# Layer 1 edge scores: where the per-head sums of three pairs of steps in four are formed

**Trace summary.** How to read it: one execution, slowest core, us unless ns; L and a number is a source line. 1 busy time by engine, 2 the same in 40 slices (tenths; PEclk the granted TensorE clock), 3 DMA queues, 4 the chain that set the end, 5 groups by cost and what they waited for, 6 DMA issues and landing times. The chain is left out here.

```text
span 6286.1 us, 70301 instructions
## 1 busy us (share of the span) xinstructions
PE 4512.7 (72%) x18094; PEld 3089.9 (49%) x18094; DVE 3404.9 (54%) x8258; ACT 1066.9 (17%) x2462; POOL 2712.7 (43%) x2773
## 2 busy tenths in 40 slices
PE   0499568868866877569649365888499998778643
PEld 0257433335753544234448244666367764555542
DVE  7337355550017888789711446888722235777622
ACT  0123100013212000011323110000033341111111
POOL 1557767740013666457430402777200007555233
PEclk9989765569987866589869786666599999888776
DMA  4100033340115998756222201444300004222333
GB/s 155 55 2 2 2 97 106 105 118 27 44 52 169 316 303 282 228 169 198 90 79 71 76 7 50 127 124 127 85 1 0 0 18 122 80 79 78 68 106 106
DMA packets 407841, 616.72 MB, mean 98 GB/s; under 512 B 76553, under 2 KB 304285, under 8 KB 407108
## 3 DMA queue, kind: packets, MB, share of 16 engines
q0 software_dynamic: 124448, 324.61, 18.3%
q1 hardware_dynamic: 279908, 284.99, 14.4%
q10 hardware_dynamic: 3154, 3.20, 0.2%
HBM read 475.70 MB, written 137.50 MB: 98 GB/s over the span
## 5 line engine op out<-in xcount | busy, mean ns | idle before, releaser
L837 POOL DMA_INDIRECT m_rows<-support,far_at x440 | 421.4, 958 | 1002.7 <-POOLq L97 738.5
L3883 POOL DMA_INDIRECT g_sp_rows<-h,src_at x440 | 452.0, 1027 | 395.6 <-POOLq L97 261.9
L3261 POOL DMA_INDIRECT g_sc_rows<-keyval,src_at x440 | 438.5, 997 | 342.2 <-DVE g1b_scores L3331 135.6
L847 PE MATMUL g_sums_bank<-g_sums_rows,g_sums_same 128*125 128x256 f32 x880 | 449.6, 623 | 112.7 <-DMA g_sums_rows<-h,far_at 49.1
L493 POOL DMA_INDIRECT records<-record,place_at x416 | 421.6, 1014 | 219.9 <-issue 125.1
L837 POOL DMA_INDIRECT g_sums_rows<-h,far_at x440 | 416.1, 946 | 149.7 <-issue 100.2
L3931 PE MATMUL g_sp_bank<-g_sp_rows,g_sp_same 128*125 128x264 f32 x880 | 427.8, 585 | 24.3 <-DVE g_sp_same L4003 23.4
L3280 PE MATMUL g_sc_pair<-g1q_parts,g_sc_near 125*128 x1320 | 310.3, 361 | 141.0 <-DVE g_sc_rows L3327 103.0
L847 PEld LDWEIGHTS g_sums_bank<-g_sums_rows,g_sums_same 128*125 128x125 f32 x880 | 201.7, 280 | 360.1 <-DVE g_sums_same L853 306.0
L847 PE MATMUL m_half<-m_rows,m_same 128*125 128x256 f32 x880 | 281.4, 423 | 58.8 <-DVE m_same L853 34.7
L879 DVE TENSOR_TENSOR g_total<-g_total,g_sums_bank 125x256 f32 x440 | 185.0, 420 | 228.8 <-PE g_sums_bank L847 224.2
(11 more groups left out here) (704 smaller groups left out, 9752.1 us busy)
## 6 DMA issues: line engine op xcount, KB each, us to landing
kept<-g_sc_rows SPq DMA_DIRECT2D x440, 128.0 KB
g_sp_rows<-kept SPq DMA_DIRECT2D x440, 128.0 KB
xnT<-sorted_rows SPq DMA_DIRECT2D x80, 256.0 KB, 2.9
answer_rows<-f_answer SPq DMA_DIRECT2D x64, 256.0 KB, 2.2
g_sc_local_in<-local_rows SPq DMA_DIRECT2D x55, 250.0 KB
g_sp_local_in<-local_rows SPq DMA_DIRECT2D x55, 250.0 KB
answer_rows<-zero SPq DMA_DIRECT2D x1, 9856.0 KB
sorted_rows<-zero SPq DMA_DIRECT2D x1, 8192.0 KB
```

Source lines behind the costliest of these rows:

```text
L837: nc.gpsimd.indirect_dma_start(self.rows[:, k, :], None, self.table, bass.IndirectOffsetOnAxis(ap=core.far_at[:, s:s + 1], axis=0)).then_i ...
L847: nc.tensor.matmul(self.halves[s % slots], self.same[:, s % self.RING, :], self.rows[:, s % self.SLOTS, :], start=True, stop=True).then_in ...
L3261: nc.gpsimd.indirect_dma_start(rows[:, k, :], None, table, bass.IndirectOffsetOnAxis(ap=core.src_at[:, s:s + 1], axis=0)).then_inc(gathere ...
L3883: nc.gpsimd.indirect_dma_start(self.rows[:, k, :], None, self.table, bass.IndirectOffsetOnAxis(ap=core.src_at[:, s:s + 1], axis=0)).then_i ...
```

**Old kernel.**

- median of three runs: 6289.86 us
- profiled execution, its own time: 6287.88 us
- its span: 6286.1 us
- mean granted TensorE clock (1.0 is 2.4 GHz): 0.794
- TensorE matmul busy: 4512.7 us (72%)
- VectorE busy: 3404.9 us (54%)
- GpSimd busy: 2712.7 us (43%)
- scalar engine busy: 1066.9 us (17%)
- last of the stage's 220 sums starts at: 2649.1 us (the first at 1981.5 us)

**Task.**

```python
# graph branch, HEADS = 4, 64 columns a head
mod_k = K[src] + 0.2 * rel[:, None, :]
scores = jnp.einsum('ehd,ehd->eh', Q[dst], mod_k) / D ** 0.5
...
x = x + _L1_gnn_ref(xn, ...) + _L1_mix_ref(xn[None], ...)[0]
```

**Modification.** The sums of pairs 0, 1, 2, 4, 5, 6, 8, ... (three in four) move from VectorE to the scalar engine, which forms each with eight activations of one step and one head (a copy of 128x64 onto itself whose sum over the columns goes to the score); every fourth pair stays with VectorE. The semaphore that frees a slot is counted on two engines accordingly. The scalar engine's program for the memory mixing, one run of instructions before, is cut into turns and stands between the sums, in the order in which TensorE and VectorE have theirs.

```diff
--- before.py
+++ after.py
@@ -3066,32 +3066,42 @@
                 pe.wait_ge(self.qkept, t + 1)
                 nc.tensor.matmul(self.banks[t % 2][:, 128:128 + P], self.context[:], self.qT[:, t % 2, :], start=True, stop=True).then_inc(self.read, 1)
 
-    def act_program(self, act):
+    def act_turn(self, act, turn):
         nc, H = self.core.nc, self.H
-        act.wait_ge(self.summed, 1)
-        nc.scalar.activation(self.root[:], self.total[:], ACT.Sqrt).then_inc(self.rooted, 1)
-        act.wait_ge(self.kshift, 1)
-        nc.scalar.activation(self.memk[:], self.memk[:], ACT.Exp).then_inc(self.mem_grown, 1)
-        for t in range(NT):
+        if turn == self.LENGTHS + NODE_LOOPS - 1:
+            act.wait_ge(self.summed, 1)
+            nc.scalar.activation(self.root[:], self.total[:], ACT.Sqrt).then_inc(self.rooted, 1)
+        if turn == self.SHIFT + 9:
+            act.wait_ge(self.kshift, 1)
+            nc.scalar.activation(self.memk[:], self.memk[:], ACT.Exp).then_inc(self.mem_grown, 1)
+        t = turn - self.CONTEXT
+        if 0 <= t < NT:
             act.wait_ge(self.shifted, t + 1)
             if t >= 2:
                 act.wait_ge(self.added, t - 1)
             nc.scalar.activation(self.kv[:, t % 2, H:2 * H], self.banks[0][0:P, H:2 * H], ACT.Copy, scale=self.inverse[:, t:t + 1]).then_inc(self.v_kept, 1)
             nc.scalar.activation(self.kv[:, t % 2, 0:H], self.kv[:, t % 2, 0:H], ACT.Exp).then_inc(self.kgrown, 1)
-        for o in range(NODE_LOOPS):
-            act.wait_ge(self.qshift, o + 1)
-            nc.scalar.activation(self.q, self.q, ACT.Exp).then_inc(self.qgrown, 1)
-            for t in range(o * BODY, (o + 1) * BODY):
-                act.wait_ge(self.turned, t + 1)
-                if t >= 2:
-                    act.wait_ge(self.read, t - 1)
-                nc.scalar.activation(self.qT[:, t % 2, :], self.banks[t % 2][:, 0:P], ACT.Copy).then_inc(self.qkept, 1)
-                act.wait_ge(self.read, t + 1)
-                if t >= 2:
-                    act.wait_ge(self.result, t - 1)
-                nc.scalar.activation(self.outT[:, t % 2, :], self.banks[t % 2][:, 128:128 + P], ACT.Copy).then_inc(self.okept, 1)
-            act.wait_ge(self.summed2, o + 1)
+        o, j = divmod(turn - self.READ, self.PERIOD)
+        if 1 <= o <= NODE_LOOPS and j == 0:
+            act.wait_ge(self.summed2, o)
             nc.scalar.activation(self.root2[:], self.total2[:], ACT.Sqrt).then_inc(self.rooted2, 1)
+        if 0 <= o < NODE_LOOPS:
+            if j == BODY + 3:
+                act.wait_ge(self.qshift, o + 1)
+                nc.scalar.activation(self.q, self.q, ACT.Exp).then_inc(self.qgrown, 1)
+            k, stage = divmod(j - 12, 2)
+            if 0 <= k < BODY:
+                t = o * BODY + k
+                if stage == 0:
+                    act.wait_ge(self.turned, t + 1)
+                    if t >= 2:
+                        act.wait_ge(self.read, t - 1)
+                    nc.scalar.activation(self.qT[:, t % 2, :], self.banks[t % 2][:, 0:P], ACT.Copy).then_inc(self.qkept, 1)
+                else:
+                    act.wait_ge(self.read, t + 1)
+                    if t >= 2:
+                        act.wait_ge(self.result, t - 1)
+                    nc.scalar.activation(self.outT[:, t % 2, :], self.banks[t % 2][:, 128:128 + P], ACT.Copy).then_inc(self.okept, 1)
 
     def dve_begin(self, v):
         nc = self.core.nc
@@ -3208,6 +3218,13 @@
     PAIRS = STEPS // 2
     PARTS = 3
     dim = D // heads
+
+    def pair_on_act(pair):
+        return pair % 4 != 3
+
+    def pairs_of_act(pair):
+        return sum(pair_on_act(p) for p in range(pair + 1))
+
     with Phase(nc, name) as ph:
         rows = ph.sb("rows", [W, SLOTS, 2 * D])
         local_in, kind_in = ph.sb("local_in", [P, 2, GROUP * W], BF16), ph.sb("kind_in", [64, 2, GROUP * W], BF16)
@@ -3217,7 +3234,7 @@
         stashed = [ph.sem(f"stashed{k}") for k in range(SLOTS)]
         marked = [ph.sem(f"marked{k}") for k in range(2)]
         const, scaled, near_set, which_set, chain_sem = (ph.sem(n) for n in ("const", "scaled", "near_set", "which_set", "chain"))
-        expanded, shifted, multiplied, scored = (ph.sem(n) for n in ("expanded", "shifted", "multiplied", "scored"))
+        expanded, shifted, multiplied, scored, act_scored = (ph.sem(n) for n in ("expanded", "shifted", "multiplied", "scored", "act_scored"))
         banks = [ph.ps_pair(f"pair{k}") for k in range(PAIR_BANKS)]
         mix = MemoryMix(core, ph)
         block = ph.block()
@@ -3249,14 +3266,27 @@
 
         @block.scalar
         def _(act):
-            mix.act_program(act)
+            for turn in range(PAIRS + 1):
+                if turn and pair_on_act(turn - 1):
+                    act.wait_ge(multiplied, turn)
+                    for s in (2 * turn - 2, 2 * turn - 1):
+                        for h in range(heads):
+                            product = rows[:, s % SLOTS, h * dim:(h + 1) * dim]
+                            ins = nc.scalar.activation(product, product, ACT.Copy, accum_out=scores[:, h, s:s + 1])
+                    ins.then_inc(act_scored, 1)
+                if turn < PAIRS:
+                    mix.act_turn(act, turn)
 
         @block.gpsimd
         def _(pool):
             for s in range(STEPS):
                 k = s % SLOTS
                 if s >= SLOTS:
-                    pool.wait_ge(scored, (s - SLOTS) // 2 + 1)
+                    pair = (s - SLOTS) // 2
+                    if pair_on_act(pair):
+                        pool.wait_ge(act_scored, pairs_of_act(pair))
+                    else:
+                        pool.wait_ge(scored, pair + 1 - pairs_of_act(pair))
                     pool.wait_ge(stashed[k], 16 * (s // SLOTS))
                 nc.gpsimd.indirect_dma_start(rows[:, k, :], None, table, bass.IndirectOffsetOnAxis(ap=core.src_at[:, s:s + 1], axis=0)).then_inc(gathered[k], 16)
 
@@ -3325,13 +3355,14 @@
                     pair = turn - 1
                     v.wait_ge(shifted, pair + 1)
                     nc.vector.tensor_tensor(keys(pair), keys(pair), banks[pair % PAIR_BANKS][:, :, 0:D], ALU.mult).then_inc(multiplied, 1)
-                if 2 <= turn:
+                if 2 <= turn and not pair_on_act(turn - 2):
                     pair = turn - 2
                     v.wait_ge(multiplied, pair + 1)
                     nc.vector.tensor_reduce(scores[:, :, 2 * pair:2 * pair + 2].rearrange("p h k -> p k h"), heads_of(keys(pair)), AX.X, ALU.add).then_inc(scored, 1)
                 if turn < PAIRS:
                     mix.dve_turn(v, turn)
-            v.wait_ge(scored, PAIRS)
+            v.wait_ge(scored, PAIRS - pairs_of_act(PAIRS - 1))
+            v.wait_ge(act_scored, pairs_of_act(PAIRS - 1))
 
 
 def segment_softmax(core, name, scores, factor, alpha, heads):
```

**Effect.** Run time stayed within half a per cent, up by 0.25%.

With the change the kernel took 6302.56 us (median of 29 runs, 6287.16 to 6309.05), against 6287.03 us before (29 runs beside them): a ratio of 1.0025 (95% interval 1.0019 to 1.0030), slower by 15.5 us. The profiled execution of after was one of its shortest, 6289.19 us (before 6287.88 us), so its whole span shows little of the difference; the stage in it does. From the first gather to the first matmul that turns the finished scores, it takes 698.8 us before (1952.7 to 2651.5) and 711.6 us after (1947.1 to 2658.7), 12.8 us more. The rest of the program, which the change leaves alone, was 11.5 us shorter in that one execution.

A forecast was written before the change was run, and what follows sets the result against it. It took nearly full DMA engines to bound the stage's first part and VectorE's order of work the second; gains of 9 and 23 us, less 5 us for TensorE's waits, gave 27 us: 6263 us, range 6228 to 6325 us.

The forecast's parts named there:

- The relief of VectorE, 32 us: In the stage of some 665 us, taking 165 of 220 sums off VectorE shortens the parts by 9 and 23 us.
- a rise of the DMA share: In the stage, DMA engines get fuller: 0.92 to 0.95 in the first part (9 us), 0.88 to 0.94 in the second (23 us).
- the two parts: The stage's first part, 190 gathers in 275 us, and second part, 226 gathers in 360 us.
- VectorE's 112 us: 165 sums of 0.678 us leave VectorE, about 58 us of it in the second part; not all comes back.
- The price of the sums: On the scalar engine, 2.1 to 3.7 us for a pair, 1.5 to 2.8 us averaged over four, plus 0.2 us mixing.
- the pace of the pairs: In the stage, a pair of steps takes 2.9 us in the first part and 3.2 us in the second.
- the way to the slower side: Sum with write-out costs 0.5 us; scalar engine, 3.2 us a turn, sets the pace: near 6330 us; slower by over 0.3%: 0.24.
- TensorE will sometimes wait for a kept tile; I take 5 us back: In the stage, the scalar engine's mixing now stands behind sums, so TensorE sometimes waits; 5 us off the gain.

**Why the prediction was wrong.**

The prediction was 6263 us, 27 us faster; measured were 15.5 us slower.

The main cause of the loss: the scalar engine's short mixing copies (about 0.25 to 0.35 us) stood behind a pair's eight sums (1.9 us), TensorE waited for them in the order of its program, and the next pairs' matmuls, and with them VectorE, came late. By the traces the 93 of 219 turns around such copies took 307.2 us where they had taken 270.2 us, 37 us more; the other 126 took 23.6 us less. With each turn's mixing copy issued ahead of the sums and nothing else changed, the kernel took 6272.7 us, ratio 0.9979 (0.9969 to 0.9989). With only the 59 of the 165 pairs moved whose sums stand just ahead of such a copy, it took 6327.2 us, ratio 1.0061 (1.0047 to 1.0075).

- **The relief of VectorE, 32 us, was about right.** With the 165 sums left out of both engines but for a copy of one column the kernel took 6255.2 us against 6287.6 us, 32.4 us less (23 to 42 by the interval); in its trace the stage was 25.6 us shorter. The prediction had it from a rise of the DMA share from 0.92 to 0.95 and from 0.88 to 0.94, worth 9 and 23 us. For the same pairs the share rose from 0.92 to 0.93 and from 0.87 to 0.91, and the two parts were 4 and 16 us shorter. So the way was right, and the sum of the two a little high. That VectorE's 112 us can't all come back, because gathers and stores must still be made, was right too: in that run VectorE waited 81.1 us for gathers.
- **The price of the sums was taken too high, and it was set against the wrong thing.** The prediction gave 2.1 to 3.7 us for a pair and set it against the pace of the pairs. Measured were 1.9 us: an activation of 64 columns takes 242 ns and the read of its accumulator 187 ns, but they overlap and a sum starts every 0.24 us. The Trainium skill, ScalarE: Activation LUTs, section What ACT_TABLE_LOAD costs, gives 186 ns + 0.833 ns per column for an activation with immediate scale and bias, by estimate 239 ns for 64 columns. The 242 ns of this trace agree. The scalar engine waited 310.7 us for products, so its throughput didn't set the pace, and the way to the slower side that the prediction named (a sum of 0.5 us, the scalar engine setting the pace) didn't happen. What counted was the 1.9 us as a delay of the copy behind it.
- **The step that failed: "TensorE will sometimes wait for a kept tile; I take 5 us back".** The wait was named and its size was wrong. The mixing turns took 37 us more than before, and 41 us more than with the sums left out, in place of 5 us. Issuing the copies ahead of the sums, with nothing else changed, gave back 30 us of the kernel's time (6302.6 to 6272.7 us). The reading erred in treating it as occasional. Every one of the 25 key/value turns and of the 50 turns of turning and reading has a copy that TensorE needs within about a turn, and 59 of these 75 had 1.9 us of sums before it that could start only after VectorE's product. That closes a loop over three engines: in the key/value turns, two turns took 2.42 + 3.91 us from product to product (pairs 60 to 70), where they had taken 2.45 + 2.84 us. By the program the product of a pair releases the copy that the product two pairs on waits for, and all even pairs were moved: so every round of the even pairs had the sums in it, though every fourth pair stayed with VectorE. By the traces the sum is -23.6 + 36.9 = +13.3 us from the first product to the last, beside the 15.5 us of the medians.
- **What stays open.** With the copies ahead of the sums the kernel is about 15 us faster than before, with the sums left out 32 us (15.5 and 25.6 us in the stage by their traces). Part of the rest is in the mixing turns still (272.5 against 265.8 us). Whether it is the sums' length before a slot comes free or copies that still meet sums of the turn before wasn't separated. In the five stretches of 13 turns in which the mixing's tiles are turned and read, the granted clock fell from 0.63 to 0.71 before to 0.54 to 0.62 after; with the sums kept away from the copies such a stretch took 39.3 us at a clock of 0.50, against 38.4 us before and 43.0 us after on average, so the clock's share is small, but it wasn't measured by itself. The sharp loss with only the 59 pairs moved (39.6 us) is larger than that of the whole change because the other turns gave nothing back.

**What to carry to other kernels.**

An idle engine has two prices: the time of the new work, and how long its old, short work now stands behind it. Before filling an engine's gaps, list the copies that another engine waits for, in the order of its program, in each turn and ask what now precedes them; put the piece that others wait for first in the turn, and the bulk work behind it. The busy share (22% of the whole span after the change, about half of the stage) says nothing of this; the wait of the consumer does.

**What the runs showed of the hardware.**

The read of the scalar engine's accumulator is an instruction of its own, of 187 ns, and costs less than it shows. In the timeline after the change a read starts about 0.15 us after its activation, and the next activation about 0.10 us after that, so activation and read repeat every 0.24 us, about the 242 ns of the activation alone, though the two rows add up to 429 ns. The 1320 activations with an accumulator brought no table load beyond the ten that the stage had before, for its Exp and Sqrt.

The granted clock of TensorE followed its idle time in one place and not in another. In the turns of the keys and values TensorE was idle for 9 of 78 us before and for 22 of 92 us with the change, and the clock stayed at 0.96 and 0.95. In the five stretches in which tiles are turned and read it was idle for 26 of 192 us before and for 40 of 215 us after, and the clock was 0.63 to 0.71 before and 0.54 to 0.62 after.
